# A recommendation kernel: one gram product per sample in its own 32 columns, one compact copy and one DRAM write, reads of 32 rows

## The chip, the cores and the metric

The kernel runs on one core of a Trainium2 chip. The time is that of one execution on the device, in microseconds (us). Three runs of the kernel before gave 619.32, 624.7 and 623.56 us; their median is 623.56 us. The profile is one more execution, of 618.92 us.

The engines are named as the profile names them: PE is TensorE's matmul stream and PEld its weight loads, DVE is VectorE, ACT is ScalarE, POOL is GpSimd, SP is SyncE. A name with a q behind it (SPq, ACTq) is the sequencer of that engine, which here issues DMAs.

## The reference, cut to what matters

For each of 2048 samples, 26 table rows of 64 numbers are gathered and normalised into 26 rows of 128; a learned 32 by 26 mix turns these into 32 vectors, which are normalised again over the 32 and joined by one vector x from the dense input. All inner products of the 33 vectors are taken, and those below the diagonal feed a linear layer and three more layers:

```python
y = layer_norm(jnp.einsum('bnd,ed->bne', sparse_t, Ws), gs, bs)
y = layer_norm(jnp.einsum('bne,pn->bep', y, Wsi), gsi, bsi)
T = jnp.concatenate([x[:, None, :], jnp.swapaxes(y, 1, 2)], axis=1)   # 33 x 128 for each sample
Z = jnp.einsum('bnd,bmd->bnm', T, T)
Zflat = Z[:, TRIL_I, TRIL_J]                                       # 528 numbers
out = layer_norm(Zflat @ Wl.T, gl, bl) * mask
h = jnp.concatenate([out, r_dense_t], axis=1)
h = relu(h @ W_top1 + b_top1); h = relu(h @ W_top2 + b_top2); y = h @ W_top3
```

## The kernel before

The 2048 samples are taken in 64 steps of 32 samples; 16 steps make a block of 512 samples, for which the linear layer and the layers behind it run once. Steps are pipelined over three rounds of one loop: in round k, step k ("now") is turned and its row variances are computed, step k-1 ("last") is mixed, projected and normalised, and step k-2 ("older") goes through the gram products.

- **POOL** gathers the table rows with 416 indirect DMAs (L411), 26 for four steps. It may run up to eight steps ahead (two buffers of four steps).
- **PE** in a round: transposes (`turn_rows`, L465), the mix (`mix_features`, L488), `times_gram` (L473), the gram products of one half of the older step (`gram_y(older, 0)`, L509), the projection (`project`, L499 and L500) of the first half and the second half of the last step, and `gram_y(older, 1)`. Between them, pieces of the linear layers (L553) of the block before stand in slots, from a table written by hand. `project` waits for ACT's `u_high` and for DVE's `u_low` (L928).
- **The gram products.** A half step is 16 samples, 4 groups t of 4 samples j. `tvec` holds for each group 128 columns (4 samples by 32 vectors) and 8 more: for each sample its x column and a column of ones. One matmul multiplies the 128 columns with all 136 (L509), so that a 128 by 136 block comes out of which the four 32 by 32 blocks on the diagonal, and the last 8 columns, are wanted. Each matmul in 32 bit floats is two entries in the trace, two weight loads and two passes: 4 matmuls of a half step are the 8 entries of L509.
- **ACT** copies the whole block out of PSUM (`copy_gram`: L689, 128 by 512, and L692, 128 by 32, for each half step) into `gram_now` and `extra_now`. `ps_z` has two banks, and one half step uses both.
- **SP** writes after every fourth step the diagonal blocks and the extra columns to DRAM (`pairs`) with 8 DMAs (L307, L309: two for each j), and reads them back as features with samples in the columns: 17 DMAs for each of three parts of a block (L324), 16 of them along diagonals of the 32 by 32 matrix with 32 rows, the last with 48 rows. For the last part of the last block the writes are shared by SP and ACT, four each, and the reads by SP, ACT and POOL: 6, 6 and 5.
- **DVE** makes the variances, scales, normalises (`norm_y`, L964, writes `tvec`) and splits numbers into a high and a low part for the fast matmuls.

The order on each engine is that of the code; waits are on semaphores.

Of the kernel before, what the change touches and what calls it, by code (L numbers as in the profile page):

```python
# [29 lines left out]
F32 = mybir.dt.float32  # L30
# [6 lines left out]
P = 128  # L37
# [19 lines left out]
TW = 4 * PJ + 8  # L57
# [3 lines left out]
ND = PJ // 2  # L61
ROFF, SXOFF, ONEOFF = PJ * ND + PJ - ND, PJ * ND + 64, PJ * ND + 96
# [100 lines left out]
def build(nc, a, out):  # L163

    ctx = ExitStack()
    with ctx:
# [30 lines left out]
        gram_now, extra_now = sb("gram_now", [P, 2, 4, PJ, TI]), sb("extra_now", [P, 2, 8, TI])  # L197
        begin = gram_now[:, 0].rearrange("p j q t -> p (j q t)")
# [28 lines left out]
        pairs = nc.dram_tensor("pairs", [ITERS * SUPERS * 4, (PJ + 2) * PJ * TI], F32, kind="Internal").ap()  # L227
        late = gram_now[:, 1].rearrange("p j q t -> p (j q t)")
# [60 lines left out]
        s_pl = sem("last_pairs_read")  # L289
# [13 lines left out]
        def write_pairs(engine, n, j):  # L303

            r, i = slice(PJ * j, PJ * j + PJ), n % 2
            at = pairs[4 * n + j]
            engine.dma_start(at[0:PJ * PJ * TI].rearrange("(p f) -> p f", p=PJ),  # L307
                             gram_now[r, i, j].rearrange("p q t -> p (q t)")).then_inc(s_gw[i], 16)
            engine.dma_start(at[PJ * PJ * TI:].rearrange("(e q t) -> q e t", e=2, q=PJ),  # L309
                             extra_now[r, i, 2 * j:2 * j + 2, :]).then_inc(s_gw[i], 16)  # L310

        def read_pairs(engine, b, part, d, done):

            first, last = READS[part]
            at = pairs[4 * (4 * b + first):4 * (4 * b + last)]
            cols = slice(first * P, last * P)
            if d <= ND:
                row = (PJ + 1) * TI
                src = at[:, d * TI:d * TI + PJ * row].rearrange("a (p s) -> p a s", s=row)[:, :, 0:TI]
                to = feat[PJ * ((d - 1) % 4):PJ * ((d - 1) % 4) + PJ, (d - 1) // 4, cols]  # L320
            else:
                src = at[:, PJ * PJ * TI + ND * TI:].rearrange("a (p t) -> p a t", t=TI)
                to = feat[0:ND + PJ, FCH - 1, cols]
            engine.dma_start(to.rearrange("p (a t) -> p a t", t=TI), src).then_inc(done, 16)  # L324

        @block.sync
        def _(sp):
# [20 lines left out]
            def write(n):  # L348
                sp.wait_ge(a_z, 8 * n + 8)
                for j in range(2 if n == ITERS * SUPERS - 1 else 4):  # L350
                    write_pairs(sp, n, j)
# [852 lines left out]
```

## Time and profile before

| | |
|---|---|
| Median of 3 runs | 623.56 us (619.32 to 624.7) |
| Profiled execution | 618.92 us, its span 617.1 us |
| PE busy | 529.7 us, 86% of the span |
| DVE busy | 510.0 us, 83% |
| ACT busy | 416.5 us, 67% |
| POOL busy | 412.6 us, 67% |
| Gram products, L509 | 140.9 us busy in 1024 entries |
| Copies out of PSUM, L689 and L692 | 76.5 and 25.0 us in 128 each |
| DMA | 36.24 MB in 63113 packets, 51972 of them under 512 B |

Busy time is the time in which an engine has an instruction under way. PE's entries overlap: one starts when the one before has taken its columns in, and ends later. So the distance between starts, which is called pitch here, and not the duration, is what an entry costs in a dense stretch. For a merged row of n entries, the pitch is (length of the row less the duration of one) / (n - 1).

### The profile page before, as it was taken

Reading aid. Unit: us, or ns where it says so; the run is one execution under the profiler, and the core shown is the slowest. Engines: PE = TensorE matmul, PEld = TensorE weight load, DVE = VectorE, ACT = ScalarE, POOL = GpSimd, SP = SyncE. Lnnn points to the kernel's source line nnn. Section 1 sums busy time; section 2 is a strip of 40 time slices with the busy share of each in tenths; the row PEclk is TensorE's granted clock in tenths of the full one; section 3 lists DMA queues with packets and bytes.
Section 4 is the critical chain, followed back from the end, with each engine's and each line's share of the span. In section 5 each row is a group of like instructions: output and inputs, shape, how many; then the busy total and the mean of one; then the engine's idle time right before and its main releaser. Section 6 shows DMA issues by size and latency. Waiting matters only on the chain.

```text
span 617.1 us, 9730 instructions
## 1 busy us (share of the span) xinstructions
PE 529.7 (86%) x3175; PEld 447.0 (72%) x3175; DVE 510.0 (83%) x980; ACT 416.5 (67%) x961; POOL 412.6 (67%) x425
## 2 busy tenths in 40 slices
PE   2769767776798989999989899999898899996688
PEld 1557656765687868887878789888687788874465
DVE  6698999888989898788999988889999988885331
ACT  0368877697668677678677777777686777883132
POOL 6777777777777777777777777777777777700100
PEclk9999999999999999999999999999999999999679
DMA  7211212331432212413142213322232114121200
GB/s 241 58 27 28 61 27 64 110 97 26 76 83 63 63 27 63 100 33 73 26 82 60 63 27 73 54 67 42 65 77 63 27 42 84 36 51 36 53 1 0
DMA packets 63113, 36.24 MB, mean 59 GB/s; under 512 B 51972, under 2 KB 52948, under 8 KB 62808
## 3 DMA queue, kind: packets, MB, share of 16 engines
q1 hardware_dynamic: 47752, 20.87, 13.8%
q0 software_dynamic: 13472, 13.75, 10.3%
q10 hardware_dynamic: 1840, 1.00, 0.7%
q8 instruction: 26, 0.43, 0.3%
q14 instruction: 23, 0.19, 0.1%
HBM read 26.66 MB, written 8.92 MB: 58 GB/s over the span
## 4 chain that ended last, share of the span: by engine, by line
PE 62%; POOL 17%; issue 9%; DVE 7%; ACT 3%; DMA 2%; ACTq 1%; DVEq 0%
PE ps_b L553 22%; POOL emb L411 17%; PE ps_z L509 13%; PE ps_u L488 7%; PE ps_t L473 5%; PE ps_y L499 5%; PE ps_y L500 3%; PE ps_t L465 2%; PE ps_b L611 1%; DVE var_y L955 1%; DVE tvec L964 1%; DVE upair L928 1%; PE ps_b L577 1%; DMA emb<-in_table,ids 1%; DVE zn L1037 1%
## 5 line engine op out<-in xcount | busy, mean ns | idle before, releaser
L411 POOL DMA_INDIRECT emb<-in_table,ids x416 | 409.6, 985 | 129.2 <-issue 125.0
L509 PE MATMUL ps_z<-tvec 128*128 128x136 f32 x1024 | 140.9, 281 | 6.8 <-issue 4.3
L509 PEld LDWEIGHTS ps_z<-tvec 128*128 128x128 f32 x1024 | 132.5, 190 | 15.2 <-issue 9.3
L675 ACT ACTIVATE ysq<-ps_y 128x512 f32<-128x512 f32 x128 | 75.4, 590 | 58.4 <-PE ps_y L500 57.5
L689 ACT ACTIVATE gram_now<-ps_z 128x512 f32<-128x512 f32 x128 | 76.5, 597 | 46.5 <-PE ps_z L509 44.5
L955 DVE TENSOR_REDUCE var_y<-ysq 128x16 f32<-128x512 f32 x128 | 86.2, 682 | 15.8 <-ACT ysq L675 13.8
L928 DVE TENSOR_TENSOR upair<-ps_u,upair 64x512 fp32r<-64x512 f32 x128 | 88.2, 689 | 11.2 <-ACT ushift L669 7.3
L499 PE MATMUL ps_y<-upair,wg_hi 128*128 128x512 f32 x128 | 61.4, 480 | 34.0 <-issue 30.3
L964 DVE TENSOR_TENSOR tvec<-ps_y,rstd_y 128x512 f32<-128x512 f32 x128 | 82.4, 686 | 2.2
L488 PE MATMUL ps_u<-mix,scaled 128*128 128x192 f32 (+4 forms) x512 | 81.0, 302 | 0.0
L668 ACT ACTIVATE upair<-ps_u 64x512 fp32r<-64x512 f32 x128 | 75.8, 592 | 7.7 <-PE ps_u L488 4.2
L488 PEld LDWEIGHTS ps_u<-mix,scaled 128*128 128x128 f32 x512 | 76.0, 191 | 0.0
L669 ACT ACTIVATE ushift<-ps_u 64x512 fp32r<-64x512 f32 x128 | 74.6, 583 | 0.0
L473 PE MATMUL ps_t<-gram,embt 128*128 128x128 f32 x416 | 59.9, 283 | 8.2 <-ACT embt L657 8.0
L473 PEld LDWEIGHTS ps_t<-gram,embt 128*128 128x128 f32 x416 | 55.2, 194 | 16.0 <-ACT embt L657 11.6
L499 PEld LDWEIGHTS ps_y<-upair,wg_hi 128*128 128x128 f32 x128 | 24.1, 188 | 56.7 <-issue 52.0
L500 PE MATMUL ps_y<-ushift,wg_lo 128*128 128x512 f32 x128 | 50.5, 395 | 0.0
L657 ACT ACTIVATE embt<-ps_t 128x512 f32<-128x512 f32 (+1 forms) x64 | 33.3, 521 | 14.7 <-PE ps_t L465 14.6
L553 PE MATMUL ps_b<-wl_hi,f_hi 128*128 128x512 f32 x80 | 33.7, 421 | 10.7 <-DVE f_lo L1019 9.6
L465 PE MATMUL ps_t<-ident,emb 128*128 128x128 f32 x208 | 36.5, 280 | 5.9 <-DMA emb<-in_table,ids 5.2
L949 DVE TENSOR_TENSOR scaled<-emb,rstd_s 128x512 f32<-128x512 f32 (+1 forms) x64 | 37.9, 593 | 2.2
L940 DVE TENSOR_REDUCE var_s<-prod 128x8 f32<-128x512 f32 (+1 forms) x64 | 37.5, 586 | 2.2
(148 smaller groups left out, 789.3 us busy)
## 6 DMA issues: line engine op xcount, KB each, us to landing
pairs<-gram_now SPq DMA_DIRECT2D x62, 128.0 KB
emb<-in_table,ids POOLq DMA_INDIRECT x416, 2.4
dense<-in_dense SPq DMA_DIRECT2D x8, 512.0 KB, 4.0
feat<-pairs SPq DMA_DIRECT2D x64, 32.0 KB
feat<-pairs SPq DMA_DIRECT2D x118, 16.0 KB
feat<-in_Wl SPq DMA_DIRECT2D x1, 1280.0 KB, 10.3
feat<-in_W SPq DMA_DIRECT2D x1, 1280.0 KB, 5.7
pairs<-extra_now SPq DMA_DIRECT2D x62, 8.0 KB
```

What stands on the lines that cost most here:

```text
L411: nc.gpsimd.indirect_dma_start(emb[it % 2][:, i, g, :], None, a["table"], bass.IndirectOffsetOnAxis(ap=ids[:, it, g, i:i + 1], axis=0),).t ...
L473: mm = pe.matmul(ps_t[:, i * P:(i + 1) * P], embt[:, i * P:(i + 1) * P], gram2[:], start=True, stop=True)
L488: mm = pe.matmul(ps_u[:, (x - BS * c) * PJ:(y - BS * c) * PJ], scaled[:, i, :, :].rearrange("p g d -> p (g d)"), mix[:, i, x - f:y - f, :] ...
L499: pe.matmul(ps_y[g][:, :], wg_hi[:], upair[:, g, :], start=True, stop=False)
L509: mm = pe.matmul(ps_z[:, t // 2, (t % 2) * TW:(t % 2 + 1) * TW], tv[:, 0:4 * PJ], tv, start=True, stop=True)
L553: mm = pe.matmul(dst, *operands(c, i), start=(at == 0), stop=(at == count - 1))
L668: nc.scalar.activation(upair[0:DS, g, :], ps_u[DS * g:DS * g + DS, :], ACT.Copy)
L675: nc.scalar.activation(ysq[:, g, :], ps_y[g][:, :], ACT.Square).then_inc(a_sq, 1)
L689: nc.scalar.activation(gram_now[:, n % 2, :, :, at].rearrange("p j q (b t) -> p (j q) b t", b=2), src[:, 0:4 * PJ], ACT.Copy)
L928: V.tensor_tensor(upair[DS:P, g, :], ps_u[DS * g:DS * g + DS, :], upair[0:DS, g, :].bitcast(F32), ALU.subtract).then_inc(d_lo_u, 1)
L955: V.tensor_reduce(var_y[:, g, :], ysq[:, g, :].rearrange("p (s q) -> p s q", q=PJ), AX.X, ALU.add).then_inc(d_vy, 1)
L964: V.tensor_tensor(tvec[:, k % 2, g, :, 0:4 * PJ].rearrange("p t (j q) -> p t j q", j=4), ps_y[g][:, :].rearrange("p (t j q) -> p t j q", t ...
```

## The change

1. `tvec` is laid out by sample: 32 vectors, x, and a one, 34 columns (`QW`) for each of the four samples of a group. `norm_y` and `x_column` write with a stride of 34.
2. In `gram_y`, each sample has its own matmul: 32 stationary columns, 34 moving columns, into the 32 PSUM partitions of sample j. So 16 matmuls for a half step in place of 4. Half step g writes bank g alone, and waits for the copy of the same half of the step before.
3. `copy_gram` is one copy of 128 by 136 in place of two (128 by 512 and 128 by 32). `extra_now` is gone.
4. `write_pairs` is one DMA of 128 rows of 1088 numbers in place of eight. `last_pairs` on ACT issues no write any more.
5. `read_pairs` steps through the scratch by one row and one place, as before, but diagonal d now begins 34 - d places into the row in front of the data. There are 17 diagonals and 2 more reads, 19 in place of 17, each of 32 rows. The first numbers of a diagonal can lie in that row in front, 1088 numbers that are filled once from the weights. The last part's reads are shared 7, 7 and 5.
6. The places of the features in the 640 rows move, with the tables that follow them; the clearing of the last rows becomes one memset.

```diff
@@ constants @@
+QW = PJ + 2
-TW = 4 * PJ + 8
+TW = 4 * QW
-ND = PJ // 2
-ROFF, SXOFF, ONEOFF = PJ * ND + PJ - ND, PJ * ND + 64, PJ * ND + 96
+ND = PJ // 2 + 1
+XOFF, ROFF, SXOFF, ONEOFF = PJ * ND, PJ * ND + PJ, PJ * ND + 2 * PJ, PJ * ND + 2 * PJ + 1
...
-        gram_now, extra_now = sb("gram_now", [P, 2, 4, PJ, TI]), sb("extra_now", [P, 2, 8, TI])
+        gram_now = sb("gram_now", [P, 2, QW, TI])
...
-        def write_pairs(engine, n, j):
-
-            r, i = slice(PJ * j, PJ * j + PJ), n % 2
-            at = pairs[4 * n + j]
-            engine.dma_start(at[0:PJ * PJ * TI].rearrange("(p f) -> p f", p=PJ),
-                             gram_now[r, i, j].rearrange("p q t -> p (q t)")).then_inc(s_gw[i], 16)
-            engine.dma_start(at[PJ * PJ * TI:].rearrange("(e q t) -> q e t", e=2, q=PJ),
-                             extra_now[r, i, 2 * j:2 * j + 2, :]).then_inc(s_gw[i], 16)
+        def write_pairs(engine, n):
+
+            at = pairs[QW * TI + n * P * QW * TI:QW * TI + (n + 1) * P * QW * TI]
+            engine.dma_start(at.rearrange("(p f) -> p f", p=P),
+                             gram_now[:, n % 2].rearrange("p q t -> p (q t)")).then_inc(s_gw[n % 2], 16)
...
+            src = bass.AP(pairs.tensor, at + (4 * b + first) * P * QW * TI,
+                          [[row, PJ], [PJ * QW * TI, 4 * (last - first)], [1, TI]])
+            to = feat[f % P:f % P + PJ, f // P, first * P:last * P]
...
             def gram_y(k, g):
                 pe.wait_ge(d_x, k + 1)
                 pe.wait_ge(d_t, 2 * k + g + 1)
-                if k + g:
-                    pe.wait_ge(a_z, 2 * k + g)
+                if k:
+                    pe.wait_ge(a_z, 2 * k + g - 1)
                 for t in range(4):
-                    tv = tvec[:, k % 2, g, t, :]
-                    mm = pe.matmul(ps_z[:, t // 2, (t % 2) * TW:(t % 2 + 1) * TW], tv[:, 0:4 * PJ], tv,
-                                   start=True, stop=True)
+                    for j in range(4):
+                        tv = tvec[:, k % 2, g, t, QW * j:QW * j + QW]
+                        mm = pe.matmul(ps_z[PJ * j:PJ * j + PJ, g, t * QW:(t + 1) * QW], tv[:, 0:PJ], tv,
+                                       start=True, stop=True)
                 mm.then_inc(s_z, 1)
...
-                src = ps_z[:, :, 0:2 * TW].rearrange("p b (t q) -> p q b t", t=2)
-                nc.scalar.activation(
-                    gram_now[:, n % 2, :, :, at].rearrange("p j q (b t) -> p (j q) b t", b=2), src[:, 0:4 * PJ],
-                    ACT.Copy)
-                nc.scalar.activation(extra_now[:, n % 2, :, at].rearrange("p e (b t) -> p e b t", b=2),
-                                     src[:, 4 * PJ:TW], ACT.Copy).then_inc(a_z, 1)
+                nc.scalar.activation(gram_now[:, n % 2, :, at], ps_z[:, g, 0:TW].rearrange("p (t q) -> p q t", t=4),
+                                     ACT.Copy).then_inc(a_z, 1)
...
             def last_pairs():
-                act.wait_ge(a_z, 2 * ALL)
-                for j in range(2, 4):
-                    write_pairs(nc.scalar, ITERS * SUPERS - 1, j)
-                act.wait_ge(s_gw[1], 64 * ITERS * SUPERS)
+                act.wait_ge(s_gw[1], 8 * ITERS * SUPERS)
                 act.wait_ge(d_fl, 4 * (SUPERS - 1))
-                for d in range(7, 13):
+                for d in range(8, 15):
                     read_pairs(nc.scalar, SUPERS - 1, len(READS) - 1, d, s_pr[len(READS) - 1])
```

On PE, in an early round with no slot work, the order of before is this (L509 is the gram product; the last two columns of a row are what it writes and reads, and the size of what is written):

```order
L473 MATMUL ps_t<-gram,embt 128x128 x4
L509 MATMUL ps_z<-tvec 128x136 x4
L446 MATMUL ps_b<-feat,zn 97x512
L499 MATMUL ps_y<-upair,wg_hi 128x512
L500 MATMUL ps_y<-ushift,wg_lo 128x512
L499 MATMUL ps_y<-upair,wg_hi 128x512
L500 MATMUL ps_y<-ushift,wg_lo 128x512
L509 MATMUL ps_z<-tvec 128x136 x4
```

and that of the change, at the same place, where the gram product is L504:

```order
L467 MATMUL ps_t<-gram,embt 128x128 x4
L504 MATMUL ps_z<-tvec 32x34 x16
L440 MATMUL ps_b<-feat,zn 98x512
L493 MATMUL ps_y<-upair,wg_hi 128x512
L494 MATMUL ps_y<-ushift,wg_lo 128x512
L493 MATMUL ps_y<-upair,wg_hi 128x512
L494 MATMUL ps_y<-ushift,wg_lo 128x512
L504 MATMUL ps_z<-tvec 32x34 x16
```

Nothing changes places on PE; each group of 4 large matmuls is now one of 16 small ones, between neighbours with 128 (or 98) stationary columns.

On SP, the first write that has its reads behind it, before:

```order
L307 DMA pairs<-gram_now 32x1024
L309 DMA pairs<-extra_now 32x2x32
L307 DMA pairs<-gram_now 32x1024
L309 DMA pairs<-extra_now 32x2x32
L324 DMA feat<-pairs 32x8x32 x16
L324 DMA feat<-pairs 48x8x32
L324 DMA feat<-pairs 32x4x32 x16
L324 DMA feat<-pairs 48x4x32
```

and in the change:

```order
L307 DMA pairs<-gram_now 128x1088
L317 DMA feat<-pairs 32x8x32 x19
L317 DMA feat<-pairs 32x4x32 x19
```

Eight writes (the last four stand here) are one, and 17 reads are 19.

## Rows read from the trace of the kernel before

**Rows 1.** The page: busy time of each engine; the chain that ended last.

```profile
PE 529.7 (86%) x3175; PEld 447.0 (72%) x3175; DVE 510.0 (83%) x980; ACT 416.5 (67%) x961; POOL 412.6 (67%) x425
...
PE 62%; POOL 17%; issue 9%; DVE 7%; ACT 3%; DMA 2%; ACTq 1%; DVEq 0%
```

**Rows 2.** Busy us of PE, PEld, DVE, ACT, POOL, then clock, by stretch.

```profile
3.00:151.00 148.00, 106.55 (x645) 86.52 (x645) 129.61 (x259) 98.80 (x222) 113.36 (x114) 1.00 0.27 75
151.00:547.00 396.00, 369.48 (x2300) 319.20 (x2300) 352.65 (x668) 292.63 (x689) 296.24 (x303) 1.00 0.27 59
```

**Rows 3.** The chain in order of time, at 80 us: start, length, what.

```profile
80.58 2.35 DMA emb<-in_table,ids
```

**Rows 4.** What ended PE's idle time before L465, 3 to 151 us: total, times.

```profile
  DMA emb<-in_table,ids: 13.6, 19
```

**Rows 5.** The last gather, and PE's last L465: start, length.

```profile
538.34 0.94 POOL L411 DMA_INDIRECT emb<-in_table,ids  x1 [0.30 <-issue]
...
546.53 0.49 PE L465 MATMUL ps_t<-ident,emb 128*128 128x128 f32 x3
```

**Rows 6.** PE in order of time from 253 us.

```profile
253.02 0.83 PE L473 MATMUL ps_t<-gram,embt 128*128 128x128 f32 x6
253.68 1.09 PE L509 MATMUL ps_z<-tvec 128*128 128x136 f32 x8
```

**Rows 7.** L509 on PE, 151 to 547 us: count, busy us, mean ns.

```profile
L509 PE MATMUL ps_z<-tvec 128*128 128x136 f32 x752 | 103.3, 280 | 2.2 <-issue 2.0
```

**Rows 8.** PE's waits, 151 to 555 us: total, times, longest.

```profile
PE ps_y L499 <- issue: 17.7, 18, 2.0
...
PE ps_t L473 <- ACT embt L657: 0.8, 3, 0.4
```

**Rows 9.** The smallest matmul, at half clock: PE, then its weight loads.

```profile
10.41 0.30 PE L435 MATMUL ps_y<-small 32*26 32x32 f32 x2
...
10.41 0.16 PEld L435 LDWEIGHTS ps_y<-small 32*26 32x26 f32 x2 [0.23 <-issue]
```

**Rows 10.** PE around one-column weights (L611).

```profile
280.10 0.40 PE L500 MATMUL ps_y<-ushift,wg_lo 128*128 128x512 f32 x1
280.43 1.88 PE L611 MATMUL ps_b<-zn,vecs 128*1 128x512 f32 x4
282.24 0.50 PE L553 MATMUL ps_b<-wl_hi,f_hi 128*128 128x512 f32 x1
282.57 0.40 PE L553 MATMUL ps_b<-wl_lo,f_hi 128*128 128x512 f32 x1
```

**Rows 11.** PE where 128-column weights follow one another.

```profile
304.63 0.39 PE L500 MATMUL ps_y<-ushift,wg_lo 128*128 128x512 f32 x1
304.86 0.40 PE L553 MATMUL ps_b<-wl_hi,f_lo 128*128 128x512 f32 x1
```

**Rows 12.** PE, then its weight loads, where 97 columns follow 128.

```profile
44.62 0.97 PE L509 MATMUL ps_z<-tvec 128*128 128x136 f32 x7
...
45.32 0.28 PEld L446 LDWEIGHTS ps_b<-feat,zn 128*97 128x97 f32 x2
```

**Rows 13.** ACT's copies by shape: count, busy us, mean ns.

```profile
L689 ACT ACTIVATE gram_now<-ps_z 128x512 f32<-128x512 f32 x128 | 76.5, 597 | 46.5 <-PE ps_z L509 44.5
...
L692 ACT ACTIVATE extra_now<-ps_z 128x32 f32<-128x32 f32 x128 | 25.0, 195 | 0.0
```

**Rows 14.** The last pairs: PE, ACTq; the chain; a 512 KB load to landing.

```profile
563.12 1.17 PE L509 MATMUL ps_z<-tvec 128*128 128x136 f32 x8 [1.41 <-DVE tvec L964]
...
567.07 0.37 ACTq L307 DMA_DIRECT2D pairs<-gram_now  x1
...
571.14 2.77 ACTq L324 DMA_DIRECT2D feat<-pairs  x6
...
568.43 2.69 DMA pairs<-extra_now
...
dense<-in_dense SPq DMA_DIRECT2D x8, 512.0 KB, 4.0
```

More of the change, by code:

```diff
@@ L349, in write @@
                 sp.wait_ge(a_z, 8 * n + 8)
-                for j in range(2 if n == ITERS * SUPERS - 1 else 4):
-                    write_pairs(sp, n, j)
+                write_pairs(sp, n)
             def read(b, part):
@@ L361, in read @@
                 if b == SUPERS - 1 and part == len(READS) - 1:
-                    for d in range(1, 7):
+                    for d in range(1, 8):
                         read_pairs(sp, b, part, d, s_pr[part])
                 else:
-                    for d in range(1, ND + 2):
+                    for d in range(1, ND + 3):
                         read_pairs(sp, b, part, d, s_pr[part])
             load_dense(0)
+            sp.dma_start(pairs[0:QW * TI].rearrange("(o f) -> o f", o=1), a["Wl"].rearrange("p c m -> p (c m)")[0:1, 0:QW * TI]).then_inc(s_front, 16)
             sp.dma_start(inds, a["c_inds"].rearrange("p a c q -> p (a c q)")).then_inc(s_wl, 16)
@@ L414, in _ @@
                         ).then_inc(s_row[it % 2][i], 16)
-            pool.wait_ge(s_gw[1], 64 * ITERS * SUPERS)
+            pool.wait_ge(s_gw[1], 8 * ITERS * SUPERS)
             pool.wait_ge(d_fl, 4 * (SUPERS - 1))
-            for d in range(13, ND + 2):
+            for d in range(15, ND + 3):
                 read_pairs(pool, SUPERS - 1, len(READS) - 1, d, s_pl)
@@ L1085, in _ @@
                 if k == 15:
[L1086 to L1087 removed]
+                    V.memset(feat[SXOFF - 4 * P:P, FCH - 1, :], 1.0).then_inc(dw, 1)
                 if last is not None:
@@ L1131, in feature_map @@
     for d in range(1, ND + 1):
-        for r in range(PJ):
+        for r in range(1, PJ):
             f = PJ * (d - 1) + r
-            if r == PJ - 1:
-                p[f], col[f] = d - 1, d * (d - 1) // 2
-            else:
-                x, y = (r, r + d) if r + d < PJ else (r + d - PJ, r + 1)
+            if r >= d or r - d + QW < PJ:
+                x, y = (r - d, r) if r >= d else (r - 1, r - d + QW)
                 p[f], q[f], col[f] = x, y, (y + 1) * y // 2 + x + 1
-    for x in range(ND, PJ):
-        f = PJ * ND + x - ND
-        p[f], col[f] = x, (x + 1) * x // 2
+    for x in range(PJ):
+        p[XOFF + x], col[XOFF + x] = x, (x + 1) * x // 2
     return p, q, col
```

37 lines of the change are left out of this document (14 added, 23 removed).

## The prediction

> **What bounds the kernel now.** I read the page first. PE is busy for 86% of the span and holds 62% of the chain that ended last, DVE is busy for 83% and holds 7%, and POOL holds 17% [rows 1]. Shares over the whole span mix stages, so the table by stretch comes next [rows 2].
>
> - From 3 to 151 us PE is busy for only 106.55 of 148 us. The chain there is one gather behind the other and then a landing, 2.35 us after the gather's start on the chain [rows 3], and PE waited 19 times, 13.6 us in all, for table rows before its transposes [rows 4]. POOL sets the pace.
> - From 151 to 547 us PE is busy for 369.48 of 396 us. Many rounds are filled to the last slot; in others PE waits before `project` (L499), 18 times and 17.7 us in all, for the high and low parts that ACT and DVE make, and hardly anywhere else [rows 8]. PE and, at such places, the ring through ACT and DVE set the pace.
> - POOL's gathers end at 538.34 + 0.94 = 539.28 us and their rows have landed by about 539.28 + 2.35 = 541.6; PE begins the last transposes at 546.53 [rows 5]. So PE is only about 4.9 us behind what POOL allows. **That caps a gain**: a much faster PE wins about 5 us there. A loss has no such cap.
> - From 547 us on come the last three steps' gram products, their way through DRAM, and the last block.
>
> **Gram products on PE.** Before, a half step is 8 entries with a pitch of (1.09 - 0.28) / 7 = 0.116 us, 0.93 us in all; L473 with 128 columns has (0.83 - 0.28) / 5 = 0.11 us [rows 6]. The change issues 16 matmuls, 32 entries. Stationary columns (4 x 32 = 128) and moving columns (4 x 34 = 136) add up to what they were, so a quarter of the pitch would be 0.029 us. Something fixed comes on top for each entry. The rows bound it: the smallest matmul of the trace, 26 by 32 columns at half clock, has a pitch of 0.30 - 0.23 = 0.07 us between its two entries, and its weight loads begin about 0.02 us apart (0.16 us for two, against 0.14 us for the second alone) [rows 9]. Its columns alone, at half clock, would take a quarter of 2 x 0.11, about 0.055 us. So the fixed part is between nothing and 0.015 us, or, if the 0.07 us is a limit of issue that the clock does not touch, the pitch is up to 0.066 us. I take 0.032, near the quarter, because the two weight loads show that entries can start much closer than 0.066: 32 x 0.032 = 1.02 us, **0.10 us more** for a half step.
>
> **Going in and out of narrow weights.** This is the larger term. L611 has one stationary column, and stands between matmuls with 128. Normally an entry follows L500 after 304.86 - 304.63 = 0.23 us [rows 11]; L611 followed after 280.43 - 280.10 = 0.33 us, 0.10 later. Its four entries have a pitch of (1.88 - 0.59) / 3 = 0.43 us, so its columns were in at 280.43 + 4 x 0.43 = 282.15. The next weight load and matmul began only at 282.24, 0.09 later, and the one behind it 0.33 us after that instead of 0.23, another 0.10, because its first weights were not loaded under the matmul before [rows 10]. Weights of 97 columns pay none of this: their load begins with the last L509 entry (44.62 + 0.97 - 0.28 = 45.31, the load at 45.32) [rows 12]. In the change every half step goes in and out once: 0.10 + 0.03 for the first 32 columns of weights + 0.09 + 0.10 = **0.32 us**. Bounds: nothing, if one column is special and 32 are not; twice that, if four positions in the array cost more than one.
>
> The Trainium skill, TensorEngine Tiling (Array Packing), Key Properties, says that changing the tiling mode drains TensorE. The trace agrees with it at L611 (0.32 us for both ways), and that rule speaks against this change, which switches twice in each half step.
>
> **The sum on PE.** A half step costs 0.10 + 0.32 = 0.42 us more. 752 entries of L509 lie between 151 and 547 us [rows 7], 94 half steps: 94 x 0.42 = 39.5 us. Cover: the 18 waits before L499 [rows 8] take up to 0.42 each, 7.6 us, as their releasers (ACT's and DVE's parts) come from work ahead of the gram products. Another 2.5 us I give to ACT's shorter copies, where ACT's next copy held L473 or stood in the same ring (0.8 us directly [rows 8], the rest a choice). Left: **+29.4 us**. Before 151 us most of it goes into waits for table rows, 13.6 us in all [rows 4]. The last transposes, at 546.53, are those of the last step, so the gram products of three steps, 6 half steps, come after 547 us and 128 - 94 - 6 = 28 before 151: 11.8 us against 13.6; not every four steps have slack, so +1.5 us (0 to 4).
>
> **ACT's copies.** Before 0.597 + 0.195 us for a half step [rows 13]. The straight line through these two, 512 and 32 numbers in a row, gives 0.28 us for 136: 0.51 us less, 128 times, 65 us of ACT's 416.5. ACT is not the bound, so beyond the 2.5 us above it counts only in the tail. Giving each half its own bank takes a wait away for which PE did not stand in line [rows 8]: nothing. DVE writes as many numbers with another stride: nothing, at most 0.05 us an instruction.
>
> **DMAs.** On SP 8 writes become 1 and 17 reads 19; SP is ahead of everybody except in the tail. The fill of the front row is one small DMA early: nothing.
>
> **The tail, from 547 us.** Of the last six half steps one is hidden under a wait (1.41 us [rows 14]), five count: +2.1. The last copy: 0.28 in place of about 0.69 us (0.60 and then 0.19, overlapping by 0.1): -0.4. The writes: before, the first is issued at 567.07 and the last, issued at 568.43, has landed 2.69 us later, at 571.12, 4.05 us in all [rows 14]. Now one DMA carries 557 KB. Below it is bounded by 0.37 of issue + 2.69 = 3.06; above by a load of 512 KB, which takes 4.0 us to landing, so 4.4. I take 4.0, the row of the same size: 0 (-1.0 to +0.4). ACT issues 7 reads in place of 6, each 2.77 / 6 = 0.46 us: +0.5, with ACT's next work behind them. Together +2.2.
>
> **Sum.** 29.4 + 1.5 + 2.2 = 33.1 us. The profiled execution took 618.92 us, so 652.0; it is 4.6 us under the median of the three runs (623.56), and I forecast for the median: 652.0 + 4.6, **657 us**. With pitches of 0.029 and 0.040, and with 0.20 and 0.35 us for the two ways, this case alone reaches from 640 to 678.
>
> **Rivals.**
>
> - *A limit on how fast entries start.* If small entries follow at 0.053 (columns at half clock) to 0.066 us (rows 9 read as a limit of issue), the half step is 1.7 to 2.1 us: +1.1 to +1.5 each with the switches, 102 to 141 us less 20 of cover. Median 709 to 750. For it: no row shows more than one small matmul in line. Against: the weight loads 0.02 us apart.
> - *The other side, faster: the four positions work side by side.* Then four samples cost little more than one, 8 x 0.032 + 0.32 = 0.58 us, 0.35 less than before. It decides as soon as the small matmuls take under 0.93 - 0.32 = 0.61 us for a half step. Then POOL is the bound, so 4.9 us of lag fall away, and 1 us of the tail: 6 us less, a median of 617.5. For it: the outputs lie in different partitions and the weights in different columns. Against: in every row one entry takes its columns in behind the other. The Trainium skill has a rule for it in TensorEngine Tiling (Array Packing), Key Properties: different tiles can execute weight loads and matmuls in parallel. No run here shows that.
> - *Narrow weights of 32 columns cost no switch* (one column was special): only 0.10 a half step, 94 x 0.10 less 2 = +7, with the tail's +0.5 a median of 631; with a pitch of 0.029 or less about 624.
> - *The change does not do what it says:* the strided copy of 136 numbers could cost as much as the old ones. That would be under 1 us in the tail and takes 2.5 us of cover away; it lies within the range.
>
> **Chances.** My case 0.60; the issue limit 0.11; side by side 0.17; no switch 0.12. The range that should hold the time 8 times in 10 is 615 to 690: it leaves out the issue limit and the fastest part of the side by side case. About 1% can be told from no change. Faster by over 1% (under 617.3) is something over half of the side by side case, 0.10; within 1% (to 629.8) is the rest of it and half of the no-switch case, 0.13; slower 0.77.
>
> **What would show it.** In the changed trace, the gram product as a row of 32 entries with a length of about 1.02 us + 0.16; a gap in the weight loads ahead of it and behind it; PE nearly full from 151 us to the end, waits before L499 shorter, and the last gather as early as before, with PE far behind it (about 38 us instead of 7). ACT's one copy at 0.28 us. In the tail one write with about 4 us to landing. I am wrong if the row is shorter than 0.6 us (side by side), if it is longer than 1.5 us (issue), or if weight loads of 32 and of 128 columns follow each other without a gap.

## The result, and the profile after

Four runs of the changed kernel gave a median of 614.27 us (613.34 to 614.73), four of the kernel before on the same chip 621.44 us (618.82 to 624.7). The ratio is 0.989, with a 95% interval of 0.985 to 0.993: **1.1% faster**, where 657 us had been forecast, 5.7% above that median. The profiled execution took 613.92 us, with a span of 612.1 us.

The page of the changed kernel: busy times, the granted clock in 40 slices (9 is full), the chain, and four groups (count, then busy us, mean ns of one, idle time before, releaser).

```profile
PE 503.5 (82%) x6247; PEld 388.7 (64%) x6247; DVE 509.1 (83%) x979; ACT 369.3 (60%) x833; POOL 412.9 (67%) x425
...
PEclk9979977778789999999989999999979799998679
...
PE 61%; DVE 16%; issue 10%; ACT 9%; POOL 2%; DMA 1%; ACTq 1%; DVEq 0%
...
L493 PE MATMUL ps_y<-upair,wg_hi 128*128 128x512 f32 x128 | 64.8, 506 | 57.0 <-issue 42.9
...
L504 PEld LDWEIGHTS ps_z<-tvec 128*32 128x32 f32 x4096 | 47.1, 114 | 42.9 <-issue 37.1
...
L504 PE MATMUL ps_z<-tvec 128*32 128x34 f32 x4096 | 61.3, 202 | 8.8 <-issue 7.7
...
L683 ACT ACTIVATE gram_now<-ps_z 128x136 f32<-128x136 f32 x128 | 36.3, 284 | 29.3 <-PE ps_z L504 26.6
```

The gram product has four times the entries, 4096, and is busy for 61.3 us where L509 was for 140.9. PE has become less busy in all (503.5 against 529.7, [rows 1]), and DVE is now the busiest engine. In the chain POOL fell from 17% to 2%, DVE rose from 7% to 16% and ACT from 3% to 9%.

The same by stretch (columns as in [rows 2]):

```profile
3.00:151.00 148.00, 105.37 (x1278) 79.32 (x1278) 126.93 (x255) 87.65 (x190) 113.14 (x115) 0.87 0.28 76
151.00:547.00 396.00, 349.97 (x4609) 274.17 (x4609) 356.24 (x675) 261.29 (x603) 296.71 (x302) 0.97 0.28 61
547.00:612.00 65.00, 48.16 (x363) 35.22 (x361) 25.52 (x48) 20.40 (x41) 2.80 (x5) 0.84 0.09 24
```

Between 151 and 547 us PE is busy for 20 us less than in [rows 2], in the same 396 us, and the clock is at 1.2 GHz for part of the time: 0.97 for 396 us is some 24 us at half clock, where [rows 2] have none. That gives back part of what PE saves. The mix is the same work in both kernels (L488 before, L482 after); here are its rows over the whole execution and from 325 to 440 us, where the clock is 1.00 in both, each time before and then after:

```profile
L488 PE MATMUL ps_u<-mix,scaled 128*128 128x192 f32 (+4 forms) x512 | 81.0, 302 | 0.0
L482 PE MATMUL ps_u<-mix,scaled 128*128 128x192 f32 (+4 forms) x512 | 93.0, 331 | 0.0
...
L488 PE MATMUL ps_u<-mix,scaled 128*128 128x192 f32 (+4 forms) x111 | 17.7, 302 | 0.0
L482 PE MATMUL ps_u<-mix,scaled 128*128 128x192 f32 (+4 forms) x120 | 19.0, 301 | 0.0
```

The same 512 entries are busy for 12 us more in the changed kernel. At full clock they take what they took (301 ns), and there the changed kernel gets through 120 of them while the kernel before gets through 111.

One half step of the gram product, PE and then its weight loads in order of time (start, length):

```profile
337.35 0.83 PE L467 MATMUL ps_t<-gram,embt 128*128 128x128 f32 x6
338.11 0.46 PE L504 MATMUL ps_z<-tvec 128*32 128x34 f32 x32
338.50 0.50 PE L493 MATMUL ps_y<-upair,wg_hi 128*128 128x512 f32 x1
338.84 0.39 PE L494 MATMUL ps_y<-ushift,wg_lo 128*128 128x512 f32 x1
...
338.11 0.35 PEld L504 LDWEIGHTS ps_z<-tvec 128*32 128x32 f32 x32
338.50 0.19 PEld L493 LDWEIGHTS ps_y<-upair,wg_hi 128*128 128x128 f32 x1
```

These six rows show where the prediction and the kernel part. L467's columns were in at 337.35 + 6 x 0.11 = 338.01; L504 begins 0.10 later (the way in). Its 32 entries take (0.46 - 0.20) = 0.26 us from the first start to the last, **0.0084 us each**, not 0.032. L493's weight load begins only at 338.50, together with its matmul, 0.13 us after the last small entry's start, and the entry behind L493 follows after 0.34 us instead of 0.23, because that load did not lie under the entry before (the way out). From 338.01 the half step holds PE for 0.49 us, and 0.11 more behind it: 0.60. Before it was 8 x 0.116 = 0.93 [rows 6]. So at full clock PE does 0.33 us less for each half step, 128 x 0.33 = 42 us less in all, where 0.42 us more for each had been forecast.

And yet only some 7 us came of it. What PE waits for from 151 to 555 us (total, times, longest), and below it one row of the same view for ACT:

```profile
PE ps_y L493 <- issue: 27.7, 38, 2.1
PE ps_y L493 <- ACT ushift L664: 10.2, 16, 0.9
...
ACT std_s L658 <- DVE var_s L928: 50.5, 48, 2.3
```

PE stands before `project` for 37.9 us, 54 times, where it was 17.7 us, 18 times [rows 8]. It arrives earlier and waits for the parts that ACT and DVE make. ACT in turn stands 50.5 us for DVE's `var_s`, 48 times; before it was 16.6 us, 22 times.

The last gather, and PE's last transposes, as in [rows 5]:

```profile
538.52 0.94 POOL L405 DMA_INDIRECT emb<-in_table,ids  x1 [0.30 <-issue]
...
543.90 0.55 PE L459 MATMUL ps_t<-ident,emb 128*128 128x128 f32 x3
```

The gathers end where they did (539.46 against 539.28). PE was 4.9 us behind their landing and is 2.1 behind it now. The end comes 5.0 us earlier in the profiled executions (612.1 against 617.1): 2.6 us up to here, the rest in the tail. The last pairs of the changed kernel:

```profile
562.32 0.66 PE L504 MATMUL ps_z<-tvec 128*32 128x34 f32 x32
...
563.34 0.34 SPq L307 DMA_DIRECT2D pairs<-gram_now  x1
...
566.07 3.27 ACTq L317 DMA_DIRECT2D feat<-pairs  x7
```

One write (544 KB in the page's units; the prediction's 557 KB are thousands of bytes) takes 2.73 us from its issue to the first read behind it; the eight took 4.07 (567.07 to 571.14, [rows 14]). 7 reads take 0.47 us each.

### The profile page after: what moved, and what is told of

It is laid out like the page before. It is cut to its first block, busy times and chain, and to the rows that moved or that the text cites. A ratio compares the mean times of both kernels' runs of the same rounds, so it can differ in the third digit from the quotient of the medians.

```text
span 612.1 us, 15659 instructions
## 1 busy us (share of the span) xinstructions
PE 503.5 (82%) x6247; PEld 388.7 (64%) x6247; DVE 509.1 (83%) x979; ACT 369.3 (60%) x833; POOL 412.9 (67%) x425
## 4 chain that ended last, share of the span: by engine, by line
PE 61%; DVE 16%; issue 10%; ACT 9%; POOL 2%; DMA 1%; ACTq 1%; DVEq 0%
PE ps_b L548 21%; PE ps_u L482 9%; PE ps_y L493 8%; PE ps_z L504 5%; PE ps_t L467 5%; PE ps_y L494 4%; PE ps_t L459 4%; DVE var_y L943 3%; POOL emb L405 2%; DVE upair L916 2%; DVE tvec L952 2%; ACT ysq L670 2%; ACT ushift L664 2%; ACT upair L663 2%; PE ps_b L606 1%
## 5 line engine op out<-in xcount | busy, mean ns | idle before, releaser
L493 PE MATMUL ps_y<-upair,wg_hi 128*128 128x512 f32 x128 | 64.8, 506 | 57.0 <-issue 42.9
L482 PE MATMUL ps_u<-mix,scaled 128*128 128x192 f32 (+4 forms) x512 | 93.0, 331 | 0.0
L482 PEld LDWEIGHTS ps_u<-mix,scaled 128*128 128x128 f32 x512 | 88.4, 216 | 0.0
L493 PEld LDWEIGHTS ps_y<-upair,wg_hi 128*128 128x128 f32 x128 | 25.0, 195 | 84.2 <-issue 66.2
L504 PEld LDWEIGHTS ps_z<-tvec 128*32 128x32 f32 x4096 | 47.1, 114 | 42.9 <-issue 37.1
L467 PE MATMUL ps_t<-gram,embt 128*128 128x128 f32 x416 | 61.4, 288 | 9.2 <-ACT embt L652 9.2
L504 PE MATMUL ps_z<-tvec 128*32 128x34 f32 x4096 | 61.3, 202 | 8.8 <-issue 7.7
L467 PEld LDWEIGHTS ps_t<-gram,embt 128*128 128x128 f32 x416 | 57.6, 201 | 16.9 <-ACT embt L652 12.2
L658 ACT ACTIVATE std_s<-var_s,eps 128x8 f32<-128x8 f32 (+1 forms) x64 | 19.2, 300 | 69.0 <-DVE var_s L928 69.0
L683 ACT ACTIVATE gram_now<-ps_z 128x136 f32<-128x136 f32 x128 | 36.3, 284 | 29.3 <-PE ps_z L504 26.6
L494 PE MATMUL ps_y<-ushift,wg_lo 128*128 128x512 f32 x128 | 53.3, 416 | 0.0
L459 PE MATMUL ps_t<-ident,emb 128*128 128x128 f32 x208 | 41.8, 317 | 1.2 <-DMA emb<-in_table,ids 0.6
```

What stands on the lines that cost most here:

```text
L467: mm = pe.matmul(ps_t[:, i * P:(i + 1) * P], embt[:, i * P:(i + 1) * P], gram2[:], start=True, stop=True)
L482: mm = pe.matmul(ps_u[:, (x - BS * c) * PJ:(y - BS * c) * PJ], scaled[:, i, :, :].rearrange("p g d -> p (g d)"), mix[:, i, x - f:y - f, :] ...
L493: pe.matmul(ps_y[g][:, :], wg_hi[:], upair[:, g, :], start=True, stop=False)
L504: mm = pe.matmul(ps_z[PJ * j:PJ * j + PJ, g, t * QW:(t + 1) * QW], tv[:, 0:PJ], tv, start=True, stop=True)
```

## The experiments

Ten more kernels ran, and two runs (e11, e12) repeat a kernel. Each is the changed kernel with one more edit, except e8 and e12, which are e4 with fillers, and e10, which is e1 with one more edit. Ratios are to executions of the kernel before on the same chip, with 95% intervals. "Tail" is the time from the start of the last gram product to the issue of the result's store in the profiled execution: 50.4 us before, 48.3 after. In e4, e8 and e12 that last gram product is a whole step's, not a half step's.

| run | edit | median us | ratio | tail us |
|---|---|---|---|---|
| the change | | 614.27 | 0.989 (0.985 to 0.993) | 48.3 |
| e1 | a sample's four groups in a row | 623.57 | 1.007 (1.004 to 1.010) | 48.4 |
| e2 | 3 filler matmuls in early rounds | 613.95 | 0.989 (0.986 to 0.992) | 48.3 |
| e3 | 0.52 us more on ACT for each copy | 614.45 | 0.991 (0.988 to 0.994) | 45.9 |
| e4 | both halves of a step in one place | 611.22 | 0.986 (0.979 to 0.992) | 48.9 |
| e5 | 0.30 us more on DVE for each half step | 629.52 | 1.011 (1.008 to 1.014) | 46.4 |
| e6 | eight writes again | 613.50 | 0.985 (0.980 to 0.990) | 46.8 |
| e7 | twice the fillers of e2 | 614.34 | 0.987 (0.982 to 0.991) | 48.4 |
| e8 | e4, and fillers in the tail | 609.44 | 0.980 (0.976 to 0.984) | 45.8 |
| e9 | less work on DVE | 612.22 | 0.984 (0.978 to 0.989) | 48.6 |
| e10 | e1 with each small matmul twice | 700.82 | 1.129 (1.124 to 1.133) | 47.0 |
| e11 | the change again | 614.18 | 0.987 (0.984 to 0.990) | 48.2 |
| e12 | e8 again | 610.19 | 0.981 (0.978 to 0.985) | 45.5 |

### Is it the positions side by side? (e1)

```diff
-                for t in range(4):
-                    for j in range(4):
+                for j in range(4):
+                    for t in range(4):
```

> The changed kernel with the two loops of the gram product exchanged: j outside, t inside, so four matmuls (eight entries) in a row use the same 32 columns of the array. Work, data, copies and DMAs are those of the changed kernel (614.3 us). Theory (the four positions work side by side, and only neighbours in different positions overlap): the 32 entries of a half step, 0.26 us from the first start to the last in the changed kernel, come one behind the other at about 0.03 us, 0.85 to 0.95 us; PE's work for a half step then is 0.35 us above that of the kernel before, and the time 630 to 650 us. Rival (a narrow entry is cheap wherever it stands): 0.26 us again, and 613 to 616 us.

The same matmuls, the same ways in and out, only the order differs: four matmuls in a row use the same columns of the array. PE in order of time:

```profile
341.53 0.40 PE L494 MATMUL ps_y<-ushift,wg_lo 128*128 128x512 f32 x1
341.86 0.91 PE L504 MATMUL ps_z<-tvec 128*32 128x34 f32 x32
342.69 0.55 PE L459 MATMUL ps_t<-ident,emb 128*128 128x128 f32 x3
```

The way in is the same (341.86 - 341.53 - 0.23 = 0.10), but 0.91 us stand where 0.46 stood, and the half step holds PE for 342.69 - 341.76 = 0.93 us instead of 0.49. The whole kernel loses its gain, 623.57 us against 620.32 for the kernel before. So the short row comes from the order over the four positions and from nothing else in the change. A position means both 32 columns of the array and the 32 PSUM partitions that they write; no run separates the two. The time was under what was expected (630 to 650 us), and so was the row: 0.91 - 0.20 = 0.71 us from the first start to the last, where 0.85 to 0.95 was expected. At 0.032 us each (see e10) the 28 steps within a position alone would be 0.90 us, so entries still overlap where the position changes.

### What is an entry in one position worth, and what is PE's time worth? (e10)

```diff
-                    for t in range(4):
+                    for t in (0, 1, 2, 3, 0, 1, 2, 3):
```

> The first experiment (four matmuls in a row in the same position, 623.6 us, half step about 1.0 us of PE) with every gram matmul issued twice: 64 entries in a half step, at a pitch of 0.03 us in each position some 0.85 to 0.95 us more, 109 to 120 us of PE's work in all. Theory (my forecast's slope was right once PE is the bound: it let 33 of 54 us through, 0.6, and 0.75 between 151 and 547 us): 0.6 to 0.8 of it arrives, 690 to 720 us. Rival (work on PE is mostly covered by the ring and the gathers, the slope between the changed kernel and the first experiment, 0.16): 640 to 650 us.

```profile
PE 649.1 (93%) x10343; PEld 553.8 (79%) x10343; DVE 513.2 (74%) x979; ACT 378.0 (54%) x833; POOL 403.0 (58%) x425
...
290.90 1.92 PE L504 MATMUL ps_z<-tvec 128*32 128x34 f32 x64
```

The page's line and one half step. 32 more entries take 1.92 - 0.91 = 1.01 us, 0.032 each: the pitch that the prediction took is that of **one position**. The time was expected at 690 to 720 us, and is 700.82. PE gets 128 x 1.01 = 129 us more work than in e1, and the kernel takes 77.3 us more: 0.60 of it reaches the end. That is near what the prediction let through of its own 54 us (33, or 0.61). Its way from PE's work to the time was sound in this direction.

Downwards it isn't. From e1 to the change a half step sheds 0.93 - 0.49 = 0.44 us, 56 us in all, and the time falls by 9.3 (0.17 of it). Part of the difference is the clock: PE's busy time falls by only 34.6 us (538.1 in e1, 503.5 in the change), since the change has more half clock, 0.930 in the mean of its profiled execution against 0.964 in e1's.

### Which engine takes over? (e3, e5, e9)

e3 puts a copy of 384 numbers into ACT's order ahead of each gram copy; e5 one of 256 numbers into DVE's ahead of each variance of y, behind the wait for ACT's squares, so on the way of that ring.

```diff
+                nc.scalar.activation(pad[:], ones[:].unsqueeze(1).to_broadcast([P, 3, P]), ACT.Copy).then_inc(a_pad, 1)
```

> The changed kernel with one more ACT copy of 384 numbers a row, from and to scratch in SBUF, ahead of each of the 128 copies of the gram product: about 0.5 us each, so that ACT is as busy as in the kernel before. Theory A (the shorter copy carries part of the gain, since the ring of a round goes through ACT): 3 to 8 us more, 617 to 622 us. Theory B (ACT has room there, the gain is PE's): 613.5 to 616 us.

```profile
L686 ACT ACTIVATE pad<-ones 128x384 f32<-128x384 f32 x128 | 66.6, 521 | 21.3 <-PE ps_z L505 19.8
```

66.6 us of instructions went back onto ACT, about the 65 us that the change had taken from it (76.5 + 25.0 before [rows 13], 36.3 after), and the time did not move clear of the noise: 614.45, with a ratio of 0.991 (0.988 to 0.994) against 0.989. So no part of the gain of over 2 or 3 us comes from ACT's shorter copy.

```diff
+                V.tensor_copy(pad[:], ones[:].unsqueeze(1).to_broadcast([P, 2, P])).then_inc(d_pad, 1)
```

> The changed kernel with one more DVE instruction (a copy of 256 numbers a row, scratch in SBUF) ahead of each of the 128 variances of y: about 0.35 us each, 45 us of DVE's work in all, of which some 33 us lie in the 47 rounds between 151 and 547 us. The first experiment put 57 us of PE's work back and cost 9.3 us, so PE's work now counts at 0.16. Theory (the ring through ACT and DVE has become the bound where PE was): DVE's work counts much more, at 0.6 or over, 25 to 40 us more, 640 to 655 us. Rival (the gathers are the bound and cover both): at 0.2 or under, up to 9 us more, 614 to 623 us.

```profile
PE 503.4 (80%) x6247; PEld 387.6 (62%) x6247; DVE 534.3 (85%) x1107; ACT 367.6 (59%) x833; POOL 411.1 (66%) x425
...
L946 DVE COPY pad<-ones 128x256 f32<-128x256 f32 x128 | 38.8, 304 | 8.9 <-ACT ysq L671 8.0 <-issue 0.4
```

DVE is busy for 25.2 us more (534.3 against 509.1), the time is 15.3 us longer than the change's 614.27, its ratio 1.011 against 0.989. So 0.6 of DVE's added busy time reaches the end. The copies add up to 38.8 us, but they overlap with their neighbours. Counted as the expectation counted them, by the length of the instructions, 0.39 arrives, which lies between its theory (0.6 or over, 640 to 655 us) and its rival (0.2 or under): DVE's work counts more than PE's 0.17, and less than expected.

```diff
-                V.tensor_reduce(var_y[:, g, :], ysq[:, g, :].rearrange("p (s q) -> p s q", q=PJ), AX.X,
+                V.tensor_reduce(var_y[:, g, 0:BS // 2], ysq[:, g, 0:256].rearrange("p (s q) -> p s q", q=PJ), AX.X,
```

> The changed kernel with each of the 128 variances of y taken over half of its samples (the other half keeps a 1, so the output is not the reference's): 0.68 us becomes about 0.35, 43 us of DVE's work less. The experiment with DVE's work added had 38.8 us more of instructions, 25 us more of DVE busy, and cost 14 us. Theory (the ring through ACT and DVE bounds the changed kernel, and the gathers stand close behind it, since PE takes up the last step's rows 11.3 us behind the last gather, and 9.1 us was the least in any round): 2 to 4 us less and no more, 610 to 612.5 us, the lag of the last step at 9 to 10 us. Rival (the gathers are far from binding): 12 to 20 us less, 594 to 602 us.

```profile
PE 508.0 (83%) x6247; PEld 394.3 (65%) x6247; DVE 476.0 (78%) x980; ACT 371.0 (61%) x833; POOL 413.8 (68%) x425
...
539.64 0.94 POOL L405 DMA_INDIRECT emb<-in_table,ids  x1 [0.30 <-issue]
...
542.45 0.55 PE L459 MATMUL ps_t<-ident,emb 128*128 128x128 f32 x3
```

33 us less on DVE give 2 us at most, within the noise of the change's own 0.989. The output of this kernel is not the reference's; it is for timing alone. The last transposes begin 542.45 - 540.58 = 1.9 us after the last gather's end: PE is only about half a microsecond behind the landing (539.64 + 2.35 = 541.99), and the gathers, which nothing here makes faster, are the floor. (The expectation's 11.3 us run from the last gather to PE's last full row of the mix, L482 at 550.75 in the change; in e9 that is 549.06 - 540.58 = 8.5 us.) So in the changed kernel two limits lie within a few us of each other: DVE's share of the ring, and behind it the gathers. More work on DVE counts at once, less work soon stops counting.

### Going in and out once instead of twice (e4)

```diff
+                    gram_y(older, 1)
...
-                if older is not None:
-                    gram_y(older, 1)
```

> The changed kernel with both halves of the gram product of a step in one place, where the first stood: 64 ways in and out of narrow weights in place of 128, about 0.3 us of PE each, 19 us of PE's work less. Theory (PE bounds the filled rounds): 3 to 8 us less, 606 to 611 us. Rival (the ring through ACT and DVE, or the gathers, bound by now): 612 to 617 us, and PE's waits before the projection grow by what the switches gave back.

PE where nothing is idle around the joined row:

```profile
336.45 0.83 PE L467 MATMUL ps_t<-gram,embt 128*128 128x128 f32 x6
337.21 0.95 PE L504 MATMUL ps_z<-tvec 128*32 128x34 f32 x64
338.10 0.50 PE L493 MATMUL ps_y<-upair,wg_hi 128*128 128x512 f32 x1
338.43 0.39 PE L494 MATMUL ps_y<-ushift,wg_lo 128*128 128x512 f32 x1
```

Both halves hold PE for 338.10 - 337.11 = 0.99 us and 0.10 behind, against 2 x 0.60: 0.11 less at this place, since the pitch within the joined row is (0.95 - 0.20) / 63 = 0.012, above 0.0084. That is 64 x 0.11 = 7 us of PE's work in all, not the 19 us that were expected. The median is 3 us under the change's, but the intervals of the two ratios overlap, so by itself e4 doesn't settle whether joining helps.

### The clock (e2, e7, e8, e12)

In the changed kernel's profile the clock falls where it did not fall in the profile of the kernel before: 0.85 in the mean from 26 to 151 us, against 1.00. That profile of the kernel before is a favourable one, with 0.986 over all. Of its 24 executions beside e1, e2, e3 and e4 the shortest took 617.23 us at 0.989 and the longest 625.32 us at 0.964; all executions of the changed kernel lie at 0.925 to 0.939. e2 and e7 put plain 128 by 128 matmuls, whose output nobody reads, ahead of each `project` in rounds 2 to 16.

```diff
+            def fill(k, g, n):
+                pe.wait_ge(d_t, 2 * k + g - 1)
+                for _ in range(n):
+                    pe.matmul(ps_y[g][:, 0:P], ident, ident, start=True, stop=True)
...
+                    if 2 <= k <= 16:
+                        fill(last, 0, 1)
```

> The changed kernel with three more wide matmuls (128 by 128, never read) in each of rounds 2 to 16, one ahead of the first projection and two ahead of the second, where PE waits for ACT and DVE anyway. Theory (the half clock between 36 and 160 us of the changed kernel follows from PE's array having less to do there): those stretches are gone or much fewer, and the time is 3 to 6 us less, 608 to 611 us. Rival (the clock falls for another reason, such as the switching to narrow weights): the stretches stay, and the 45 extra matmuls, 0.22 us each, cost 0 to 5 us: 614 to 619 us.

> The second experiment with twice as many fillers in rounds 2 to 16, two ahead of the first projection and four ahead of the second, 1.3 us a round at full clock. With half of that the stretches at half clock up to 150 us came to 24 us in the trace in place of 37 in the changed kernel, and the time was the same. Theory (the clock follows how much the array has to do): hardly any half clock is left between 40 and 150 us; the fillers then either fit into PE's waits (609 to 612 us) or push the rounds themselves (615 to 620 us). Rival (the clock falls on account of the narrow weights): stretches as in the second experiment or more.

The stretch from 26 to 151 us of the change, then of e7:

```profile
26.00:151.00 125.00, 93.72 (x1242) 70.75 (x1240) 110.32 (x214) 83.24 (x183) 95.43 (x98) 0.85 0.22 55
```

```profile
26.00:151.00 125.00, 102.69 (x1410) 83.84 (x1409) 109.22 (x212) 82.03 (x182) 95.44 (x98) 0.97 0.20 55
```

The mean clock of 0.85 is 125 x 0.15 / 0.5 = 37.5 us at 1.2 GHz; e7 brings it down to about 7, and POOL is busy for the same 95.4 us in both. The time does not move, 613.95 and 614.34: the 608 to 611 and 609 to 612 us that e2's and e7's theories hoped for did not come. Before 151 us PE works in the shadow of the gathers; slower PE there costs nothing that the fillers don't cost too. Narrow weights by themselves don't bring the half clock: e1 has as many of them and as many ways in and out, keeps PE busy for 98.01 us of this stretch, and has 0.95; e10, busy for 115.02 us, has 0.99.

No run raised the clock between 151 and 547 us, where the change has 0.97 and e7 too. What those 24 us at half clock cost is not shown.

In the tail the gathers no longer cover it. e8 joins the halves as e4 does and puts 32, 8 and 5 such matmuls into places where PE would idle behind the last gram product.

```diff
+            def warm(n):
+                pe.wait_ge(a_hi, 2 * ALL)
+                pe.wait_ge(d_lo_u, 2 * ALL)
+                for _ in range(n):
+                    pe.matmul(ps_u[:, 0:P], ident, ident, start=True, stop=True)
...
+                if older == ALL - 1:
+                    warm(32)
```

> The fourth experiment (both halves of the gram product in one place; 0.986 of the time before) with fillers in the tail: 32 wide matmuls, never read, behind the last gram product while PE waits for the last features, 8 and 5 more ahead of the transposes of z. Theory (the tail pays for a half clock after its two long waits, 6.8 us at the first and second of them, in which a matmul with 512 columns has a pitch of 0.43 in place of 0.23 us): 3 to 6 us less than the fourth experiment's 611.2, so 605 to 608 us, with the granted clock at full from 547 us to the end. Rival (what follows the waits is bound by ACT and DVE, or the fillers delay the first matmul): 610 to 613 us.

> The eighth experiment once more (halves joined, fillers in the tail), in the same call as the changed kernel, since their intervals touch. Theory (the tail at full clock and 19 us less of PE's work are worth 3 to 6 us together): 0.976 to 0.984 of the time before and 0.4 to 1.3% under the changed kernel. Rival (the difference was that of two calls): within 0.3% of the changed kernel.

> The changed kernel itself once more, beside the runs of the kernel before on the same chip: the ratio was 0.989 (0.9852 to 0.9927). All theories: 0.985 to 0.993, 612 to 616 us.

The tail's stretch of e8:

```profile
547.00:612.00 65.00, 52.80 (x385) 41.46 (x383) 23.78 (x45) 19.14 (x38) 2.79 (x5) 0.97 0.08 23
```

The clock is 0.97 where the change has 0.84, and the tail takes 45.8 and 45.5 us (e8, e12) against 48.9 in e4 and 48.3 and 48.2 in the change (and e11). Side by side on one chip, six executions each, e12 gave 610.19 us (0.981; 0.978 to 0.985) and the change 614.18 (0.987; 0.984 to 0.990); e12's longest, 611.68 us, is under the change's shortest, 612.00. **e8 beats both kernels**: about 2% under the one before, both times. The 609.44 us of its first run were above the 605 to 608 expected.

### One write or eight (e6)

```diff
+            for a, b in ((0, PJ), (PJ, QW)):
+                engine.dma_start(at[r, a * TI:b * TI],
+                                 gram_now[r, n % 2, a:b].rearrange("p q t -> p (q t)")).then_inc(s_gw[n % 2], 16)
```

> The changed kernel with its one write of four steps' products issued as eight DMAs, as before the change (32 rows of 1024 numbers and 32 rows of 64 for each j, the last of them four from SP and four from ACT). Theory (the one write is worth what the tails show: from the last gram matmul to the first read 5.1 us before the change and 3.34 us in it): 1.5 to 2 us more, 615.8 to 616.3 us, all behind 560 us. Rival (the write is worth nothing beyond the shorter copy ahead of it): within 0.5 us of 614.3.

The last pairs of e6:

```profile
563.50 0.61 PE L507 MATMUL ps_z<-tvec 128*32 128x34 f32 x32
...
564.48 1.72 SPq L309 DMA_DIRECT2D pairs<-gram_now  x4
...
568.58 3.27 ACTq L319 DMA_DIRECT2D feat<-pairs  x7
```

From the first issue to the first read it is 4.10 us, against 2.73 with one write: the one write is worth 1.4 us at this place. The time doesn't show it (613.5, within the intervals of the change, where 615.8 to 616.3 was expected), and the tail is 1.5 us shorter than the change's. The clock explains that. The stretch from 580 to 592 us of the change, then of e6:

```profile
580.00:592.00 12.00, 9.14 (x33) 7.00 (x32) 4.96 (x8) 3.38 (x6) 0.00 (x0) 0.72 0.01 1
```

```profile
580.00:592.00 12.00, 8.70 (x43) 6.66 (x42) 5.83 (x11) 3.87 (x8) 0.00 (x0) 1.00 0.01 1
```

While PE waits for the last features the clock falls in both (0.50 from 568 to 572 us). Only in the change does it fall a second time, when PE has its matmuls to do. The way from the first read to the store takes 44.3 to 45.0 us in all profiles with that second fall (the kernel before, the change, e1, e2, e4, e7, e9, e11), and 41.1 to 42.0 us in those without it (e3, e6, e8, e10, e12); e5, with a shorter one, has 42.8. So the second fall costs about 3 us and the first, which e3 and e6 have and e8 has not, under 1. e3, e6 and e10 escaped it without a filler; why is not settled.

## Why the prediction was wrong, point by point

**What bounds it** was read rightly for the gathers: before 151 us they set the pace, and they cap a gain at about 5 us in the main part. The last gather moved by 0.2 us, and e9 comes within about 0.5 us of the landing of the rows. Of the ring through ACT and DVE the prediction said that it sets the pace at some places; it carried this only as cover for a loss.

**The step that failed: the pitch of the gram products.** "I take 0.032, near the quarter": the columns were counted as if one entry took its columns in behind the other, as every row of the kernel before has it. But no row there has two matmuls in different columns of the array, one behind the other. The change measured 0.0084 us an entry over four positions; e10 against e1 0.032 in one. The half step's row was forecast at 1.02 + 0.16 us and is 0.46 long. The sign of all that followed hung on this. Taken one after the other, 32 entries with a quarter of the columns cost what 8 full ones did; four at a time they cost about a quarter of it.

**The rival "side by side" was the true one.** It had 8 x 0.032 + 0.32 = 0.58 us a half step (measured 0.49 + 0.11 = 0.60), a cap by POOL, 6 us less and a median of 617.5. Measured against its own base (623.56) it gives 0.990; the ratio is 0.989. That the two are so close is partly luck: it gave 4.9 us to the main part and 1 to the tail, and the profiled executions show 2.8 and 2.2; it had neither the half clock nor the ring through ACT and DVE as a limit. It got a chance of 0.17. Against it stood only that serial rows are serial, which is no evidence on rows that don't exist. The Trainium skill's rule in TensorEngine Tiling (Array Packing), Key Properties, that different tiles can load weights and multiply in parallel, is what this trace shows, and only for the right order: in e1 the same tiles one after the other take 0.91 us, in turn 0.46.

**The ways in and out were right**: 0.32 forecast. Measured 0.10 in, and on the way out 0.11 behind the bare load; the rest is 0.49 - 0.10 - 0.26 = 0.13 from the last start to the next weight load, less the last entry's own columns (a quarter of 0.116, 0.03), 0.10. Together 0.31. So the Trainium skill's rule in TensorEngine Tiling (Array Packing), Key Properties, that a change of mode drains TensorE agrees with what the trace shows at 32 columns as at one. Its cost is simply smaller than what the four positions give: 0.31 us against 0.93 - 32 x 0.0084 = 0.66. (At L611 itself the rows give 0.10 + 0.09 + 0.10 = 0.29; the prediction's 0.32 has 0.03 in it for the first 32 columns.) The rival "no switch" is refuted.

**From PE's work to the time.** Upwards the working held (e10: 0.60; forecast 0.61). Downwards 42 us of PE's work gave 7. Three things stand against it, and how much each took is not shown. The 18 waits of [rows 8] grew to 54, 17.7 to 37.9 us: what is late next are `u_high` and `u_low`, and e5 against e3 shows that work added to DVE counts where work added to ACT does not. The gathers stand close behind. And the half clock made PE's other work longer, as the 12 us of the mix show.

**ACT's copy**: 0.28 us forecast, 0.284 measured; that it hides, within 2 or 3 us, e3 shows. But the 2.5 us given to it as cover have no run for them.

**The tail**: the write was taken at 4.0 us, the row of the same size, and took 2.7, below the lower bound of 3.06. The load of 512 KB was a poor neighbour. Reads 0.47 us each, as forecast. The copy is shorter as forecast. Forecast +2.2 in all. Measured, from the last gram product's start to the store, -2.2 (50.42 to 48.25): the gram product up to the copy's start -0.5 (565.15 to 566.35 before, 562.32 to 563.03 after), the copy up to the first issue -0.4, the write -1.3, and the rest +0.1. The other half steps of the five lie before that start.

**Not foreseen: the clock.** The forecast had no term for it. In the early stretch raising it gained nothing (e7). In the tail its second fall costs about 3 us, but the kernel before pays them as well (44.4 us from the first read to the store, 44.5 in the change), so they are no part of the difference; they are what e8 gains. Between 151 and 547 us its cost is open. The prediction also reads [rows 9] as at half clock. The lengths bear that out (a 128 by 128 entry takes 0.42 us at 13.49 us, L439, and 0.27 later, L465); the granted clock, 1.00 there in the profile, does not.

**What stays open**: how the 7 us divide exactly, and what they would have been at full clock from 151 to 547 us. The profiled executions give 2.8 us up to the last gram product and 2.2 in the tail; two more lie between the profiled pair and the medians: the profiled execution of the kernel before was a short one, at 618.92 us against 621.44. Whether e4's joining is worth something by itself is not shown either.

## What to carry to other kernels

When a change makes something that no row of the trace shows, look at whether the serial pitch of the rows is a property of the engine or of the one shape that was ever used; a rival that differs in just this deserves more than the chance that "all rows look serial" leaves it. Small matmuls with 32 stationary columns belong issued in turn over the four column positions, in groups long enough to pay about 0.3 us for going in and out. The value of an engine's time is not one number: ask separately what adding to it costs (here 0.6) and what taking away gives (here 0.17), because another limit, DVE and then the gathers, may stand right behind. And when the engine that gets faster is PE, read its granted clock again: the half clock can give back part of what was saved.

## What the runs showed of the hardware that was not expected

- Entries in four column positions start 0.0084 us apart, in one position 0.032: nearly a factor of four between the two pitches (e10 less e1 for the second), and 0.46 against 0.91 us for the same 32 entries from the order of issue alone. The Trainium skill, TensorE: Matmul & The Clock Gate, Part 3, has weight loads overlap with matmuls in flight only where the row group differs. Here all matmuls use all 128 rows and differ in columns alone, and 32 weight loads and 32 passes run within 0.46 us; the measurement decides.
- The granted clock fell to half in stretches where PE was busy for nearly the same share as before: from 26 to 151 us 93.72 us at a mean of 0.85, before 95.35 us at 1.00. e7 raised the busy time to 102.69 us and the clock to 0.97. But e1 was busy for 98.01 us at 0.95, so PE's busy time alone doesn't order them.
- A write of 544 KB from 128 partitions had landed, for its reader, 2.73 us after its issue; eight writes with the same bytes 4.10 us after the first issue.
